# Two-layer LoRA and adapter matmul by seven block products: saves, b loads, the h addition and the order between the layers rearranged

**Profiler page.** How to read it: one execution, slowest core, us unless ns; L and a number is a source line. 1 busy time by engine, 2 the same in 40 slices (tenths; PEclk the granted TensorE clock), 3 DMA queues, 4 the chain that set the end, 5 groups by cost and what they waited for, 6 DMA issues and landing times.

```text
span 2570.7 us, 26669 instructions
## 1 busy us (share of the span) xinstructions
PE 2533.7 (99%) x11136; PEld 2093.1 (81%) x11136; DVE 1656.3 (64%) x970; ACT 971.3 (38%) x631; POOL 162.6 (6%) x165
## 2 busy tenths in 40 slices
PE   8989899999999999999999999999999999999999
PEld 7878688888888888888887888888888888888887
DVE  4556655555555555456568777777767776776774
ACT  4232123322233223323225454544545445453542
POOL 0001000010000000000000101001010010101000
PEclk9999999999999999999999999999999999999999
DMA  7678984656645565556568876949687695967854
GB/s 258 240 296 280 330 300 158 221 206 212 210 179 204 207 211 190 199 185 227 182 242 285 269 251 210 337 148 332 207 241 267 191 346 166 301 222 234 290 180 131
DMA packets 134523, 600.59 MB, mean 234 GB/s; under 512 B 15748, under 2 KB 33284, under 8 KB 82436
## 3 DMA queue, kind: packets, MB, share of 16 engines
q1 hardware_dynamic: 103664, 529.64, 56.5%
q0 software_dynamic: 30592, 69.24, 12.4%
q10 hardware_dynamic: 148, 0.01, 0.0%
HBM read 489.76 MB, written 109.05 MB: 233 GB/s over the span
## 4 chain that ended last, share of the span: by engine, by line
PE 92%; DVE 4%; DMA 3%; ACT 1%; issue 0%; SPq 0%; POOL 0%; DVEq 0%; POOLq 0%; ACTq 0%
PE ps L1308 15%; PE ps L1311 15%; PE ps L1310 15%; PE ps L1215 14%; PE ps L1216 14%; PE ps L1217 14%; PE ps L1225 1%; DMA raw<-in_x_units 1%; PE ps L1169 1%; PE ps L1168 1%; DMA y_parts<-t 1%; DVE w_lo L906 0%; DVE xa L925 0%; DVE h_rows L954 0%; DMA w_made<-raw 0%
## 5 line engine op out<-in xcount | busy, mean ns | idle before, releaser
L1215 PE MATMUL ps<-x_hi,w_hi 128*128 128x512 f32 x1776 | 692.9, 390 | 18.0 <-DVE x_lo L930 17.9
L1308 PE MATMUL ps<-w_hi,yc_hi 128*128 128x512 f32 x1792 | 697.3, 389 | 4.3 <-DVE w_lo L1093 3.5
L1311 PE MATMUL ps<-w_hi,yc_lo 128*128 128x512 f32 x1792 | 697.1, 389 | 0.0
L1310 PE MATMUL ps<-w_lo,yc_hi 128*128 128x512 f32 x1792 | 697.1, 389 | 0.0
L1217 PE MATMUL ps<-x_hi,w_lo 128*128 128x512 f32 x1776 | 692.4, 390 | 0.0
L1216 PE MATMUL ps<-x_lo,w_hi 128*128 128x512 f32 x1776 | 692.4, 390 | 0.0
L906 DVE TENSOR_TENSOR w_lo<-raw,w_hi 128x2048 fp32r<-128x2048 f32 x111 | 254.2, 2291 | 295.1 <-ACT w_hi L718 294.9
L718 ACT CAST w_hi<-raw 128x2048 fp32r<-128x2048 f32 x111 | 212.1, 1913 | 531.6 <-PE ps L1217 277.4
L1215 PEld LDWEIGHTS ps<-x_hi,w_hi 128*128 128x128 f32 x1776 | 334.4, 188 | 88.4 <-ACT w_hi L718 11.2
L1308 PEld LDWEIGHTS ps<-w_hi,yc_hi 128*128 128x128 f32 x1792 | 336.3, 188 | 75.2 <-issue 4.3
L1311 PEld LDWEIGHTS ps<-w_hi,yc_lo 128*128 128x128 f32 x1792 | 336.3, 188 | 70.0
(11 more groups left out here) (78 smaller groups left out, 1466.6 us busy)
## 6 DMA issues: line engine op xcount, KB each, us to landing
k_raw<-in_weight_units SPq DMA_DIRECT2D x76, 1024.0 KB, 7.3
raw<-in_base_units SPq DMA_DIRECT2D x71, 1024.0 KB, 6.9
raw<-w_made SPq DMA_DIRECT2D x56, 1024.0 KB, 5.1
y_in<-y_parts SPq DMA_DIRECT2D x112, 512.0 KB, 6.7
raw<-in_weight_units SPq DMA_DIRECT2D x52, 1024.0 KB, 6.5
xa<-in_x_units SPq DMA_DIRECT2D x39, 1024.0 KB, 6.9
raw<-in_x_units SPq DMA_DIRECT2D x32, 1024.0 KB, 6.8
T<-in_weight_units SPq DMA_DIRECT2D x32, 1024.0 KB, 11.2
```

The costliest lines, as they stand in the source:

```text
L1215: nc.tensor.matmul(bank, wh[:, r, o], xh[:, r, :], start=first, stop=False, skip_group_check=True)
L1308: nc.tensor.matmul(bank, yh[:, k, s], kh[:, r, :], start=(starts and r == 0), stop=False, skip_group_check=True)
L1310: nc.tensor.matmul(bank, yh[:, k, s], kl[:, r, :], start=False, stop=False, skip_group_check=True)
L1311: mm = nc.tensor.matmul(bank, yl[:, k, s], kh[:, r, :], start=False, stop=(stops and r == UK - 1), skip_group_check=True)
```

**Old kernel.**

| | us |
|---|---|
| median of 3 runs | 2572.77 (2572.33 to 2575.95) |
| the profiled execution's own time | 2572.33 |
| its span | 2570.7 |
| TensorE busy with matmuls | 2533.7 (99%) |
| VectorE busy | 1656.3 (64%) |
| ScalarE busy | 971.3 (38%) |
| GpSimd busy | 162.6 (6%) |
| moved by DMA | 600.59 MB, mean 234 GB/s |

**Task.**

```python
# x: (8, 512, 2048) f32
def L0(x, adapter_ids, base_weight, base_bias, lora_A_w, lora_B_w):
    result = jnp.einsum('bsd,od->bso', x, base_weight) + base_bias   # base_weight (2048, 2048)
    A = lora_A_w[adapter_ids]                                        # (8, 16, 2048), chosen from 32
    Bw = lora_B_w[adapter_ids]                                       # (8, 2048, 16)
    h = jnp.einsum('bsd,brd->bsr', x, A)
    return result + jnp.einsum('bsr,bor->bso', h, Bw)

def L1(x, weight, adapter_ids):
    return jnp.einsum('bsi,boi->bso', x, weight[adapter_ids])        # weight (8, 2048, 2048)

x = x + L0(x, itok_B_6_15, base_weight, base_bias, lora_A_w, lora_B_w)
x = x + L1(x, weight, itok_B_3_7)
```

**Patch.** Five things change. The save of a summed unit is issued by ScalarE, behind the cast of that unit, and no longer by GpSimd behind the sum. The plain load of b_in is issued by SyncE within its order of loads; GpSimd keeps the two accumulating loads of each pair. The adding, casting and splitting of h of batch 1 move from the end of step h_before(1, 1) + 1, right behind its w_lo, to the beginning of the next step, as for the other batches. For the last pair the parting of u and v5 moves one step later, and SyncE's order of loads and stores between the layers is another. In the second layer VectorE's sum into T stands ahead of yc_lo.

```diff
--- before.py
+++ after.py
@@ -133,7 +133,7 @@
     def part_step(j, quarter):
 
         if j == NP - 1:
-            return unit(j, ENDS[quarter], 3) + (5, 5, 3, 5)[quarter]
+            return unit(j, ENDS[quarter], 3) + (5, 5, 4, 6)[quarter]
         return unit(j, ENDS[quarter], 3) + (5, 5, 5, 9)[quarter]
 
 
@@ -418,6 +418,16 @@
                 sp.dma_start(a_in[:, :, :].rearrange("p k r -> p (k r)"),
                              lora_a_cols[bass.ds(lora, 1)].rearrange("l p e -> (l p) e")).then_inc(a_loaded, 16)
 
+            def load_b(t):
+                j, i = t // 8, t % 8
+                b = 2 * j + (0 if i < 4 else 1)
+                chunk = (0, 1, 2, 3, 0, 1, 2, 3)[i]
+                lora = sp.value_load(ids[0:1, b:b + 1], min_val=0, max_val=N_LORA - 1)
+                if t > 0:
+                    sp.wait_ge(b_lo_done, t)
+                sp.dma_start(b_in[:, :], lora_b_rows[bass.ds(lora, 1), :, chunk * CW:(chunk + 1) * CW].broadcast_to(
+                    [P // RANK, RANK, CW])).then_inc(b_loaded, 16)
+
             def place(j, quarter):
 
                 s, t = 2 * j, 2 * j + 1
@@ -475,6 +485,9 @@
                 for b in range(NB):
                     if n == (step_after(h_before(b - 1, 1)) if b > 0 else 0):
                         load_a(b)
+                for t in range(8 * NP):
+                    if n == (step_after(b_last(t - 1) - 1) if t > 0 else 0):
+                        load_b(t)
                 for j in range(NP):
                     for y in (Y11, Y21, Y22, Y12):
                         for c in range(2):
@@ -541,21 +554,19 @@
             load_r(0, E_P1, 1, weight)
             load_t(0, 1, weight)
             load_y(0, E_P1)
+            keep_y(NP - 1, Y22, 0)
+            keep_y(NP - 1, Y12, 0)
             load_r(0, E_P1, 2, weight)
             load_t(0, 2, weight)
             load_t(0, 3, weight)
-            keep_y(NP - 1, Y22, 0)
-            keep_y(NP - 1, Y12, 0)
+            keep_y(NP - 1, Y22, 1)
+            load_r(0, E_P1, 3, weight)
+            load_y(0, E_Q5)
+            keep_y(NP - 1, Y12, 1)
+            store_parts(NP - 1, Y22)
+            load_r(0, E_Q3, 0, weight)
             load_r(0, E_Q3, 1, weight)
             load_r(0, E_Q3, 2, weight)
-            load_y(0, E_Q5)
-            load_r(0, E_P1, 3, weight)
-            keep_y(NP - 1, Y22, 1)
-            keep_y(NP - 1, Y12, 1)
-            load_r(0, E_Q3, 3, weight)
-            store_parts(NP - 1, Y22)
-            load_r(0, E_Q3, 0, weight)
-            load_y(0, E_Q3)
             store_parts(NP - 1, Y12)
             for b in range(NB):
                 if b > 0:
@@ -563,11 +574,10 @@
                     load_r(b, E_Q3, 1, weight)
                     load_r(b, E_Q3, 2, weight)
                     store_o(b - 1, E_Q4, 0)
+                load_r(b, E_Q3, 3, weight)
+                load_r(b, E_P2, 0, weight)
+                load_y(b, E_Q3)
                 if b > 0:
-                    load_r(b, E_Q3, 3, weight)
-                load_r(b, E_P2, 0, weight)
-                if b > 0:
-                    load_y(b, E_Q3)
                     store_o(b - 1, E_Q4, 1)
                 load_y(b, E_P6)
                 for i in range(1, 4):
@@ -622,32 +632,14 @@
                 nc.gpsimd.tensor_tensor(tile, tile, eye[:, :].unsqueeze(1).broadcast_to([P, UK, P]), ALU.add
                                         ).then_inc(w_plus_i, 1)
 
-            def save_w(n):
-
-                p, q = at[n][1:]
-                c, g = ORDER[q]
-                if plus_i(*at[n]):
-                    pool.wait_ge(w_plus_i, n_plus_i[n])
-                else:
-                    pool.wait_ge(w_summed, n_summed[n])
-                pool.dma_start(w0_made[(None, None, 0, 1, None, 3, 2)[p], 2 * c + g], raw_of("w", n)[:, :]
-                               ).then_inc(w_saved[place_of["w", n] % 4], 16)
-
-            def load_b(t):
-
+            def add_b(t):
                 j, i = t // 8, t % 8
-                b = 2 * j + (0 if i < 4 else 1)
-                chunk = (0, 1, 2, 3, 0, 1, 2, 3)[i]
+                b = 2 * j + 1
                 lora = pool.value_load(ids[0:1, b:b + 1], min_val=0, max_val=N_LORA - 1)
-                if t > 0:
-                    pool.wait_ge(b_lo_done, t)
+                pool.wait_ge(b_loaded, 16 * (t + 1))
+                chunk = i - 4 + 2
                 pool.dma_start(b_in[:, :], lora_b_rows[bass.ds(lora, 1), :, chunk * CW:(chunk + 1) * CW].broadcast_to(
-                    [P // RANK, RANK, CW])).then_inc(b_loaded, 16)
-                if i in (4, 5):
-                    pool.wait_ge(b_loaded, 16 * (t + 1))
-                    pool.dma_start(b_in[:, :], lora_b_rows[bass.ds(lora, 1), :, (chunk + 2) * CW:(chunk + 3) * CW
-                                                           ].broadcast_to([P // RANK, RANK, CW]), accum_op=ALU.add
-                                   ).then_inc(b_added, 16)
+                    [P // RANK, RANK, CW]), accum_op=ALU.add).then_inc(b_added, 16)
 
             pool.wait_ge(ids_loaded, 32)
             for n in range(NU):
@@ -664,11 +656,9 @@
                                                 ).then_inc(w_part_plus_i if r < LAST else w_plus_i, 1)
                 elif plus_i(*at[n]):
                     add_i_to_w(n)
-                if summed(*at[n][:2]):
-                    save_w(n)
                 for t in range(8 * NP):
-                    if n == (b_last(t - 1) if t > 0 else 0):
-                        load_b(t)
+                    if t % 8 in (4, 5) and n == b_last(t - 1):
+                        add_b(t)
 
             def add_i(b, p, i):
 
@@ -707,15 +697,21 @@
         def _(act):
             def hi_w(n):
 
+                sums = summed(*at[n][:2])
                 if plus_i(*at[n]):
                     act.wait_ge(w_plus_i, n_plus_i[n])
-                elif summed(*at[n][:2]):
+                elif sums:
                     act.wait_ge(w_summed, n_summed[n])
                 else:
                     wait_loaded(act, "w", n)
                 if n >= 3:
                     act.wait_ge(w_used, n - 2)
                 nc.scalar.copy(w_hi[n % 3][:, :, :].rearrange(FLAT), raw_of("w", n)[:, :]).then_inc(w_hi_done, 1)
+                if sums:
+                    j, p, q = at[n]
+                    c, g = ORDER[q]
+                    act.dma_start(w0_made[(None, None, 0, 1, None, 3, 2)[p], 2 * c + g], raw_of("w", n)[:, :]
+                                  ).then_inc(w_saved[place_of["w", n] % 4], 16)
 
             def hi_x(pp, g):
                 if pp % 7 in FORMED:
@@ -808,7 +804,7 @@
                     b, half = h_at[n - 2]
                     if half == 0:
                         copy_h(b)
-                    elif b != 1:
+                    else:
                         hi_h(b)
                 if n - 3 in at:
                     j, p, q = at[n - 3]
@@ -820,8 +816,6 @@
                     hi_a(*h_at[n])
                 if n > 0:
                     hi_w(n)
-                if n == h_before(1, 1) + 1:
-                    hi_h(1)
                 for pp, g in fills_at.get(n, ()):
                     if (pp, g) != (0, 0):
                         hi_x(pp, g)
@@ -1062,7 +1056,7 @@
                         nc.vector.tensor_tensor(w_lo[0][:, r, :], raw_of("w", 0)[:, part_of(r)],
                                                 w_hi[0][:, r, :].bitcast(F32), ALU.subtract
                                                 ).then_inc(w_part_lo_done if r < LAST else w_lo_done, 1)
-                if n - 2 in h_at and h_at[n - 2][1] == 1 and h_at[n - 2][0] != 1:
+                if n - 2 in h_at and h_at[n - 2][1] == 1:
                     add_h(h_at[n - 2][0])
                     lo_h(h_at[n - 2][0])
                 take(n)
@@ -1070,9 +1064,6 @@
                     lo_a(*h_at[n])
                 if n > 0:
                     lo_w(n)
-                if n == h_before(1, 1) + 1:
-                    add_h(1)
-                    lo_h(1)
                 if n + 1 < NU and summed(*at[n + 1][:2]):
                     sum_w(n + 1)
                 if n == 0:
@@ -1129,13 +1120,13 @@
                     take(NU + v)
                 if v < NV:
                     lo_k(b, p, i)
+                    if p in (E_P1, E_Q3, E_P2):
+                        sum_t(b, p, i)
                 if v == 1:
                     lo_y(0, E_P1)
                 if i == 3 and 7 * b + p + 1 < 7 * NB:
                     f = 7 * b + p + 1
                     lo_y(f // 7, f % 7)
-                if v < NV and p in (E_P1, E_Q3, E_P2):
-                    sum_t(b, p, i)
                 part(NU + v)
                 if v >= 4 and i in (1, 3):
                     d, o = (v - 4) // 28, (v - 4) % 28 // 4
```

**Forecast.** TensorE was taken to bound the kernel, busy 2533.7 of 2570.7 us. The terms, +8 for the shifted load and store chain and -3.5 for the w_lo waits, gave +4.5 us: 2577 us, in 2560 to 2592.

**Outcome.** Change in run time: +1.1%.

| | before | after |
|---|---|---|
| median of 4 runs, us | 2572.55 (2571.66 to 2575.95) | 2601.10 (2600.53 to 2601.36) |
| span of the profiled execution, us | 2570.7 | 2600.7 |
| ratio, 95% interval | | 1.0108 (1.0096 to 1.0120) |

A forecast was written before the change was run, and what follows sets the result against it.

The forecast's parts named there:

- loading b on SyncE moves no bytes and lies off the path: First layer, plain load of b_in on SyncE: claimed to move no bytes and lie off the path; no cost.
- a gain of 3.5 us at the second layer's beginning: u parts (4.9 us of VectorE) move behind one more w_lo, which should remove the 3.5 us of w_lo waits.
- h behind the forming of x: First layer, second batch: h_rows near 279.5 us, TensorE stalls 10.5 us, plus 2 for the clock, largely taken off later.
- the shift of the chain behind the save: First layer: next save follows a cast ending near 280 us; loads and stores behind move 5 to 10 us, taken as 8.
- the old 10.8 us wait at 312 to 323 us: TensorE's wait that takes up most of the new h stall, claimed to hang on loads and stores, not on TensorE.
- The strongest way to the other side: Saves land 3 to 4 us earlier throughout the first layer, x_lo waits shrink, 2559 us; faster by over 0.2%: 0.30.
- two x_lo waits and two w_lo waits: TensorE's listed operand waits before the change: x_lo 17.9 us together, w_lo 3.5 us; some 2 us more from the clock.

**Why the prediction was wrong.**

The forecast was slower, 2577 us in 2560 to 2592. It was slower by 28.6 us, at 2601.1. Two loads whose place in SyncE's order changed made some 24 of these, and the prediction priced neither. That the direction came out as forecast is luck: the cost that it had named, the later h work, measured 1.3 to 2.0 us by itself, and the gain that it had named did not come.

**The main causes.** With the work between the layers changed and nothing else, the kernel took 13.5 us more; with one y load alone (for Q3 of the second layer's first batch) put back ahead of the stores of v's parts, the changed kernel took 12.7 us less. With b loads on SyncE and saves on ScalarE it took 10.3 us more, with the saves alone 1.1 us less, so the b loads cost 11.4 us. Together 13.5 and 10.3 make 23.8 of the 28.6 us.

**The first step that failed: "loading b on SyncE moves no bytes and lies off the path".** Bytes were the wrong thing to count. On GpSimd the load waited only for its own buffer. On SyncE it stood behind loads that wait for a ring buffer, and those wait for a save. In the first pair it was issued at 241.79 us in place of 223.2. GpSimd's accumulating load follows it, then ScalarE's cast, 18.4 us late, and behind that cast, in ScalarE's order, every cast of w. The trace before had the warning: ScalarE already idled 9.01 us for this load (its cast of b_rows at 240.23 us), so it had no slack to give. With b loads and saves moved and nothing else, that cast was 13.9 us later than with the saves alone, and TensorE stood 3.5 us near 262 to 272 us and went on at a lower clock: 146 matmuls in the 40 us from 260 us on, in place of 176.

The Trainium skill, page "DMA: Bandwidth & Descriptors", section "Issuing engines are not separate DMA queues", says that DMAs from the scalar, sync and gpsimd engines interleave on the same 16 DMA engines, and that issuing from several saves only initiating time. For the saves the runs agree: moved from GpSimd to ScalarE alone, they left the time at a ratio of 0.9996. For the b load the issuer did matter: its place in SyncE's order moved the issue by 15.0 us (238.25 in place of 223.3 us), because the semaphore waits ahead of it are the issuer's.

**The second failed step: a gain of 3.5 us at the second layer's beginning.** The prediction looked at VectorE (the parting of u moves behind one more w_lo) and gave SyncE's new order no term at all. The w_lo waits are indeed no longer listed. But the y load for Q3 of the first batch went behind the stores of v's parts, which wait for VectorE, and behind one more unit load. It was issued 11.6 us later, once the 15.9 us by which the first layer ended later are taken off (1391.88 - 1364.34 - 15.9), and it landed 18.75 us after issue in place of about 7 (1364.34 to ScalarE's cast at 1371.53). For the longer landing the trace offers the traffic issued just ahead of it in the same queue, four stores of 512 KB and five unit loads of 1 MB. The share of busy DMA engines was no different (0.93 from 1380 to 1400 us, and 0.96 before from 1360 to 1380). Put back ahead of the stores of v's parts and of four of the unit loads, the load was there after about 7 us again (1386.04 to the cast at 1393.21). ScalarE stood 22.60 us for the late load, the copies of the PSUM banks behind that cast came late, and TensorE waited 12.0 us for one. The gain itself is not borne out either: with that load put back, the stretch behind the first layer still took 2.9 us more than before: a wait of 4.1 us stands there in place of the w_lo waits, and the granted clock was 0.97 from 1320 to 1430 us against 1.00.

**The step that was right in its mechanism and wrong in its size: h behind the forming of x.** The forecast was a wait of 10.5 us for h_rows, h_rows ready near 279.5 us, the next save near 280, and a net cost of 8 us. With the h work and the saves changed the wait was 9.9 us, h_rows were ready at 280.3, the save was issued at 278.35, and the net cost was 2.0 us; with the h work alone the wait was 12.4 us and the cost 1.3 us, inside the interval. That h_rows came so near is in part luck: the save ahead was issued at 253.47 us, 3.8 us before the 257.3 that the forecast took, and the load of x behind it took 10.40 us, some 4 more than the forecast leaves for it.

The term that was mis-sized is the shift of the chain behind the save, priced at 8 us. With the h work and the saves changed the chain did move: the load of x ahead of the old 10.8 us wait at 312 to 323 us was issued at 314.41 in place of 308.40, and TensorE went on behind that wait at 327.83 in place of 322.98, 4.9 us later. Before, it had gone on there at half pace (twelve matmuls of 0.43 us in place of 0.23, and a first one of 0.77 in place of 0.47), which by my estimate had cost 2.7 us; now it went on at full pace. What is left is some 2 us. Nor does that chain hang on loads and stores alone, as the forecast had it: the save ahead of that load stood behind a cast for which ScalarE had waited 8.44 us for TensorE.

With the h work alone the old wait is wholly gone: a wait inserted ahead of another is first taken from that one, here 12.4 us for 10.8. The clock went the same way. In the kernel before, TensorE worked behind the old wait at a granted clock of 0.80 for 12 us, and with the h work alone both stretches there were at full clock,

```profile
300.00:320.00 20.00, 20.00 (x90) 16.57 (x89) 10.82 (x8) 1.91 (x1) 2.67 (x4) 1.00 0.99 349
320.00:360.00 40.00, 40.00 (x179) 33.10 (x178) 29.47 (x22) 14.22 (x10) 5.50 (x4) 1.00 0.81 303
```

(stretch, its length, busy us and count of PE, PEld, DVE, ACT and POOL, then PEclk, DMA share, GB/s), while 260 to 300 us, where the new wait lay, had 0.83: the penalty too was moved and not added.

**The strongest way to the other side** was that saves land earlier on a hardware queue. They did in places (4.32 us at 235.15 in the changed kernel and 6.21 us at 253.47 in the run with saves and h changed, against 10.26 us at 91.22 before), but they took up to 12.89 us elsewhere, and the kernel with the saves alone changed was not faster (ratio 0.9996).

**A loss that its list left out.** The prediction counts two x_lo waits and two w_lo waits. TensorE's waits before hold another, 8.5 us for the first w_lo in the first 12 us; it was 7.3 us after and plays no part in the outcome.

**What stays open.** The other 4.8 us. The intervals of the two runs that make up the 23.8 us (6.9 to 15.7 us for b loads and saves, 9.5 to 18.0 us for the work between the layers) are wide enough to hold them. In the profiled executions the first layer ended 15.9 us later in the changed kernel and 7.7 us later with b loads and saves alone. Two shares of the 8.2 us between them can be read there, by counts of matmuls and not tested by themselves. From 260 to 360 us the changed kernel has 21 matmuls fewer (339 against 360), some 4.8 us by my estimate at 0.226 us each: with b late, the x load that h now stands behind was issued at 280.40 in place of 265.78, and the h wait grew from 9.9 to 14.9 us. In the first 60 us it has 14 fewer (200 against 214, at a granted clock of 0.97 against 1.00), some 3.2 us by the same estimate, with a wait of 3.9 us near 24 us. There the second w unit's cast began at 19.54 us in place of 16.69 before. A b load is issued ahead of that unit on SyncE, but this doesn't explain it: the cast began at 18.02 in the kernel with only b loads and saves moved, which has the same order there, and at 17.95 with the saves alone, which has no b load on SyncE at all.

**What to carry to other kernels.**

Before a DMA moves to another issuer, or within one issuer's order, list the semaphore waits that stand ahead of it in the new place and the engine that will stand still until it lands; here the bytes and the queue said little. A new wait on the bound engine may be taken from the next wait behind it (12.4 us cost 1.3 us here, as a wait of 10.8 us went), so look for that one before pricing it. Where a load already ends an engine's idle time in the profile, it has no slack, and that engine comes later by nearly as much as the load is issued later (13.9 us for 15.0 us here).

**What was unexpected in the hardware's behaviour.**

A save that stands behind a cast in ScalarE's order did not wait for the cast's end, as both only read the tile: in the changed kernel the save was issued at 267.45, and the cast of the same tile began at 267.44 us and took 1.91. With the saves alone changed one was issued at 275.55, 2.2 us before its cast began (277.71), while ScalarE was still at another cast (275.37, 1.92 us). The prediction had put the save at the cast's end.

Behind this kernel's long stalls TensorE ran at half pace for a while. In the chain of the changed kernel the matmuls that follow the 14.9 us wait stand at twice the usual distance,

```profile
297.10 0.43 PE ps L1208
297.53 0.43 PE ps L1206
```

where 0.23 us is usual, and the granted clock of 280 to 300 us, the stall included, was 0.59:

```profile
280.00:300.00 20.00, 5.14 (x14) 3.76 (x13) 11.94 (x8) 4.80 (x4) 0.00 (x0) 0.59 0.59 223
300.00:320.00 20.00, 20.00 (x88) 16.48 (x87) 12.68 (x11) 4.24 (x3) 1.28 (x1) 0.98 0.89 349
```

The distance of 0.43 us is that of the level of 1.2 GHz, 0.23 us that of 2.4 GHz. The wait of 3.9 us near 24 us was followed by the same (seven matmuls 0.43 us apart), the one of 1.6 us near 22 us with b loads and saves alone was not (0.23 us from its second matmul on).
